# The gated layer of a graph network: sums of scaled messages in float32r, split in a high part and a rest

## The chip, the cores and the metric

One core of a Trainium2 chip runs the whole program. The metric is the device time of one execution in microseconds (us), the median of three runs.

## The reference, cut to what matters

A graph has 3125 nodes with 96 features and 100,000 edges, sorted by their target `dst`. Four layers follow one another, each on a normalised and rectified copy of the features: a power iteration, three graph convolutions, a message layer and a gated layer. The change touches the last one alone:

```python
edge_input = jnp.concatenate([x[src], edge_attr], axis=-1)
messages = _gelu(edge_input @ mW1 + mb1) @ mW2 + mb2
gates = jax.nn.sigmoid(_gelu(edge_input @ gW1 + gb1) @ gW2 + gb2)
aggregated = jax.ops.segment_sum(messages * gates, dst, num_segments=x.shape[0])
combined = jnp.concatenate([x, aggregated], axis=-1)
update = _gelu(combined @ uW1 + ub1) @ uW2 + ub2
h = x + update          # then a layer norm with ln_g and ln_b
```

## The kernel before

The first three layers (counts of edges as a dense matrix, power iteration, convolutions, message layer) are the same before and after. The message layer (`message_layer`, L721 to L891) is of use for comparison: it gathers rows of 96 features in the same way as the gated layer gathers rows of 192.

The gated layer (`gated_layer`) first multiplies the node features by the node halves of `mW1` and `gW1` and stores the result, 3125 rows of 192 numbers, in a table in memory (`first_rows`). Then it goes through the edges in 98 groups of 1024: 128 partitions, and `GT` = 8 edges in each. The second matrix of the messages is moved behind the sum over edges: what is summed are 96 GELU outputs and a column of ones (`passed`, 97 columns), each times its gate.

There is no planner: each engine has its own program, written out over 98 groups, and semaphores order them. For each group:

- POOL (L996) issues eight indirect DMAs, one for each of the eight columns of edges. Each reads 128 indices (`src_i`) and fetches 128 rows of the table into `rows`, a ring of 7 groups. POOL waits (`rows_used`) only for a slot of the ring.
- SP loads the edge features (`edge`, 3 slots); PE multiplies them by the edge halves of the first matrices (`mix_edges`, L1171), a group ahead.
- DVE adds the products to the gathered rows (`add_edges`, L1062). ACT takes the GELU of the gate half (L1014, `gated`) and of the message half (L1017, `passed`).
- DVE multiplies by `gW2` (L1068) and adds up (L1071); ACT takes a tanh of half of that (L1022, `gate`). The sigmoid is half of this tanh plus one half.
- For each step of 64 target nodes that the group's edges reach (`group_steps` reads from a table in SBUF which steps; nearly always there is one, in all 99), DVE adds the sums of an earlier step to `aggT` (`add_total`, L1079), compares targets with node numbers (L1096) and multiplies the outcome by tanh plus one (L1098). PE multiplies: the 97 columns of `passed` are the weights, the 64 columns of `onehot` move, eight matmuls added up in one of two banks (L1182).

DVE's order is one of turns. In turn g it adds the edges of group g, sums the gates of group g - 1 and makes the one-hot matrices of group g - 2:

```python
for turn in range(NG + 2):
    if turn < NG:
        add_edges(turn)
    if 0 < turn <= NG:
        sum_gates(turn - 1)
    if turn > 1:
        steps = make_onehots(turn - 2)
```

ACT's turn g has the GELUs of group g and the gate of group g - 1, so the gate that `make_onehots` needs was opened one turn earlier. PE mixes the edges of group g + 1 and sums group g - 2. After the last group, PE, ACT and DVE compute the update from `aggT` (L1197 to L1208), and DVE the layer norm.

## Time and profile before

| what | value |
|---|---|
| median of 3 runs | 4011.79 us (4011.43 to 4013.28) |
| the profiled execution | 4009.6 us |
| its span, first to last instruction | 4007.9 us |
| busy: PE, DVE, POOL, ACT | 2437.9, 1719.5, 1512.3, 575.9 us |
| gathers of the gated layer (L996) | 784, 757.7 us busy, 966 ns each |

Times in the rows are microseconds from the start of the span unless marked ns. PE is TensorE (PEld its weight loads), DVE VectorE, ACT ScalarE, POOL GpSimd, SP the queue of plain DMAs. A matmul on float32 data is recorded as two instructions. "Issue" is idle time in which an engine waited for nothing that the profile shows.

### The profile page before, as it was taken

How to read it: one execution, taken by the hardware profiler on the slowest of the kernel's cores; microseconds unless marked ns; L12 is line 12 of the kernel's file. 1: busy time of each engine (PE TensorE's matmuls, PEld its weight loads, DVE VectorE, ACT ScalarE, POOL GpSimd, SP SyncE). 2: the span in 40 equal slices, each digit the busy share in tenths (PEclk: the TensorE clock that was granted, in tenths of full speed). 3: DMA queues.
4: the chain of work that ended last, by engine and by line, in shares of the span. 5: the costliest groups of instructions: out<-in, count | busy, mean ns of one | idle time of the engine just before them, and what ended most of it. 6: DMA issues, size and time to landing. Idle time of an engine off the chain costs nothing. (4 is left out here: it accounts for less than half of the span.)

```text
span 4007.9 us, 55232 instructions
## 1 busy us (share of the span) xinstructions
PE 2437.9 (61%) x16327; PEld 1738.7 (43%) x16328; DVE 1719.5 (43%) x3403; ACT 575.9 (14%) x943; POOL 1512.3 (38%) x1593
## 2 busy tenths in 40 slices
PE   4776666799999969972222222223455675666754
PEld 1111111399999967752222222223334443444432
DVE  6777777753333363331111111111345555555553
ACT  0011222240000040000000000000011111111110
POOL 0000000000000000006777777776177777777760
PEclk9667778789999979985555555555577668776775
DMA  0000000000000000003333333332133333333320
GB/s 24 0 0 0 0 0 0 1 3 2 2 2 2 1 4 1 1 10 106 79 79 79 79 79 79 79 79 47 55 90 91 91 91 91 91 90 91 91 70 12
DMA packets 107960, 179.54 MB, mean 45 GB/s; under 512 B 41060, under 2 KB 69273, under 8 KB 107771
## 3 DMA queue, kind: packets, MB, share of 16 engines
q0 software_dynamic: 62720, 115.71, 11.8%
q1 hardware_dynamic: 45050, 61.19, 5.2%
q8 instruction: 134, 2.20, 0.2%
q14 instruction: 56, 0.45, 0.0%
HBM read 171.98 MB, written 4.80 MB: 44 GB/s over the span
## 5 line engine op out<-in xcount | busy, mean ns | idle before, releaser
L996 POOL DMA_INDIRECT gate_rows<-first_rows,gate_src_i x784 | 757.7, 966 | 276.4 <-issue 238.5
L780 POOL DMA_INDIRECT msg_rows<-h_rows,msg_src_i x784 | 740.3, 944 | 256.9 <-issue 238.6
L868 PE MATMUL msg_sums<-msg_onehot,msg_rows 128*96 128x64 f32 x1584 | 276.5, 369 | 726.2 <-DVE msg_onehot L827 726.2
L770 POOL IOTA msg_iota<- 128x3189 f32 x1 | 2.8, 2801 | 1787.1 <-POOLq L581 1787.1
L868 PEld LDWEIGHTS msg_sums<-msg_onehot,msg_rows 128*96 128x96 f32 x1584 | 260.8, 278 | 741.8 <-issue 741.8
L373 PE MATMUL cnt_sums<-dense_work 128*128 x1096 | 442.2, 497 | 205.0 <-DVE dense_work L322 153.7
L513 PE MATMUL hop_sums<-dense_work,dense_counts 125*128 125x192 f16 x6250 | 522.7, 248 | 16.7 <-DVE dense_t L475 8.7
L513 PEld LDWEIGHTS hop_sums<-dense_work,dense_counts 125*128 125x128 f16 x6250 | 519.5, 98 | 19.7 <-DVE dense_t L475 9.5
L1182 PE MATMUL gate_sums<-gate_onehot,gate_passed 128*97 128x64 f32 x1584 | 252.6, 343 | 356.4 <-DVE gate_onehot L1098 356.4
L1171 PE MATMUL gate_sums<-gate_we,gate_edge 128*128 128x256 f32 (+1 forms) x784 | 418.1, 700 | 21.7 <-DVE gate_rows L1062 16.5
L1182 PEld LDWEIGHTS gate_sums<-gate_onehot,gate_passed 128*97 128x97 f32 x1584 | 234.9, 252 | 440.5 <-DVE gate_onehot L1098 440.5
L322 DVE TENSOR_SCALAR dense_work<-dense_work,cnt_key,cnt_start_at 128x500 f16 x1096 | 400.1, 408 | 0.0
L1062 DVE TENSOR_TENSOR gate_rows<-gate_rows,gate_sums 128x1536 f32<-128x1536 f32 x98 | 171.9, 1754 | 452.1 <-DMA gate_rows<-first_rows,gate_src_i 452.1
L373 PEld LDWEIGHTS cnt_sums<-dense_work 128*128 x1096 | 110.4, 101 | 526.8 <-issue 483.0
L818 DVE TENSOR_TENSOR msg_rows<-msg_rows,msg_edge 128x768 f32<-128x768 f32 x98 | 94.0, 959 | 445.0 <-DMA msg_rows<-h_rows,msg_src_i 445.0
L1171 PEld LDWEIGHTS gate_sums<-gate_we,gate_edge 128*128 128x128 f32 x784 | 218.9, 294 | 146.9 <-issue 116.4
L318 DVE TENSOR_TENSOR dense_work<-dense_work 128x256 f16 x548 | 160.3, 292 | 195.6 <-issue 163.9
L707 PE MATMUL conv_sums<-dense_work,dense_counts 125*128 125x288 bf16 x1875 | 236.9, 291 | 7.9 <-DVE dense_t L641 7.9
L795 ACT ACTIVATE msg_rows<-msg_rows 128x768 f32<-128x768 f32 x98 | 82.6, 843 | 916.4 <-DVE msg_rows L818 916.4
L707 PEld LDWEIGHTS conv_sums<-dense_work,dense_counts 125*128 125x128 f16 x1875 | 186.4, 100 | 58.2 <-DVE dense_t L641 8.6
L475 DVE TENSOR_REDUCE dense_t<-hop_sums 125x384 f32<-125x768 f32 (+1 forms) x70 | 61.0, 871 | 327.5 <-PE hop_sums L513 327.5
L1014 ACT ACTIVATE gate_gated<-gate_rows 128x768 f32<-128x768 f32 x98 | 82.7, 843 | 807.8 <-DVE gate_rows L1062 807.8
(217 smaller groups left out, 2009.0 us busy)
## 6 DMA issues: line engine op xcount, KB each, us to landing
msg_edge<-edges SPq DMA_DIRECT2D x98, 384.0 KB, 3.1
msg_rows<-h_rows,msg_src_i POOLq DMA_INDIRECT x784, 2.5
gate_edge<-edges SPq DMA_DIRECT2D x98, 128.0 KB, 2.1
gate_rows<-first_rows,gate_src_i POOLq DMA_INDIRECT x784
first_rows<-gate_first SPq DMA_DIRECT2D x6, 375.0 KB
all_x<-x SPq DMA_DIRECT2D x1, 1171.9 KB
h_rows<-all_h SPq DMA_DIRECT2D x1, 1171.9 KB
out<-all_x SPq DMA_DIRECT2D x1, 1171.9 KB
```

The source lines that it names most:

```text
L318: nc.vector.tensor_tensor(near[:, bass.ds(s & 1, 1), :].rearrange("p a (c i) -> p (a c) i", i=2), pairs2, src_n[:, bass.ds(tile, 2)].unsqu ...
L322: nc.vector.tensor_scalar(hot[:, bass.ds(s & 1, 1), i, 0:WIN * NT].rearrange("p a c -> p (a c)"), iota, key[:, bass.ds(tile + i, 1)], star ...
L373: end_of_pair = nc.tensor.matmul(sums[:, b, 0:WIN * NT], near[:, bass.ds(s & 1, 1), :].rearrange("p a (c i) -> p i (a c)", i=2)[:, i, :], ...
L513: last = nc.tensor.matmul(sums[:, g0 + i, 0:2 * D], counts[0:NP, at:at + 128], half[frm][:, k, :], start=(k == 0), stop=(k == NT - 1))
L707: last = nc.tensor.matmul(sums[:, 4 * (q % 2) + i, 0:3 * D], counts[0:NP, at:at + 128], parts[:, j, :], start=(j == 0), stop=(j == NT - 1))
L780: nc.gpsimd.indirect_dma_start(out=rows[:, r, k, :], out_offset=None, in_=table, in_offset=bass.IndirectOffsetOnAxis(ap=src_i[:, at:at + 1 ...
L818: nc.vector.tensor_tensor(rows[:, r, :, :], rows[:, r, :, :], edge[:, r, :, :], ALU.add).then_inc(added, 1)
L868: last = nc.tensor.matmul(sums[0:D, 0, 0:SPAN], rows[:, group % RING, k, :], onehot[:, k, :], start=(k == 0), stop=(k == GT - 1))
L996: nc.gpsimd.indirect_dma_start(out=rows[:, r, k, :], out_offset=None, in_=table, in_offset=bass.IndirectOffsetOnAxis(ap=src_i[:, at:at + 1 ...
L1062: nc.vector.tensor_tensor(to, to, products, ALU.add).then_inc(added, 1)
L1171: last = nc.tensor.matmul(sums[:, bank, to:to + end - frm], edge[:, group % SLOTS, half, :], we[:, frm:end], start=True, stop=True)
L1182: last = nc.tensor.matmul(total[group % LAG], passed[:, group % KEPT, k, :], onehot[:, group % LAG, k, :], start=(k == 0), stop=(k == GT - 1))
```

## The change

The gate no longer scales the one-hot matrix, but the messages. ACT makes the gate itself (half of the tanh plus one half), scales each of the eight 97-column rows by it (`scaled`), and copies the result to float32r (`parts`, index 0), which keeps the high part of each number. DVE subtracts that from `scaled` and writes the rest, also as float32r (`split_rows`, index 1). DVE's comparison writes `onehot` directly in float32r, with no multiplication behind it, and into one buffer instead of two.

On PE the roles are exchanged: the 64 columns of `onehot` are the weights, and the 194 columns of both parts move; one group of eight matmuls gives 64 nodes by 2 x 97 sums in one bank (`total`). DVE adds the two halves (`collect`, a reduction over pairs), PE transposes the result into another bank (`turn_total`, `total_T`), and DVE adds it to `aggT` (`add_turned`). At a step, DVE adds the sums of two steps before, collects those of the step before, and compares. `passed` goes from six buffers to two, since PE no longer reads it.

```diff
--- before.py
+++ after.py
@@ -41,6 +41,7 @@
 GROUPS = [(m, min(4, NT - m)) for m in range(0, NT, 4)]
 
 F32 = mybir.dt.float32
+F32R = mybir.dt.float32r
...
@@ -896,10 +897,14 @@
         dst_f = m.sb("dst_f", [EP, ET], F32)
         iota = m.sb("iota", [EP, N + SPAN], F32)
         rows = m.sb("rows", [EP, RING, GT, 2 * D], F32)
-        onehot = m.sb("onehot", [EP, LAG, GT, SPAN], F32)
+        onehot = m.sb("onehot", [EP, GT, SPAN], F32R)
+        scaled = m.sb("scaled", [EP, 2, GT, D + 1], F32)
+        parts = m.sb("parts", [EP, 3, GT, 2, D + 1], F32R)
+        whole = m.sb("whole", [SPAN, D + 1], F32)
+        half = m.sb("half", [EP, 1], F32)
         table = nc.dram_tensor("first_rows", [N, 2 * D], F32, kind="Internal").ap()
         edge = m.sb("edge", [4 * DE, SLOTS, 2, EP], F32)
-        passed = m.sb("passed", [EP, KEPT, GT, D + 1], F32)
+        passed = m.sb("passed", [EP, 2, GT, D + 1], F32)
         gated = m.sb("gated", [EP, 2, GT, D], F32)
         gate = m.sb("gate", [EP, 3, GT], F32)
         aggT = m.sb("aggT", [D + 1, N + SPAN], F32)
@@ -922,7 +927,8 @@
         hid = m.sb("hid", [D, 4 * NP], F32)
         t = m.sb("t", [NP, NT, D], F32)
         sums = m.ps("sums", [128, 8, BANK], F32)
-        total = [sums[0:D + 1, b, 0:SPAN] for b in (6, 7)]
+        total = sums[0:SPAN, 6, 0:2 * (D + 1)]
+        total_T = sums[0:D + 1, 7, 0:SPAN]
...
@@ -984,6 +992,7 @@
                            allow_small_or_imprecise_dtypes=True).then_inc(made, 1)
             nc.gpsimd.memset(aggT[:, :], 0.0).then_inc(made, 1)
             nc.gpsimd.memset(passed[:, :, :, D:D + 1], 1.0).then_inc(made, 1)
+            nc.gpsimd.memset(half[:, :], 0.5).then_inc(made, 1)
...
@@ -1012,16 +1021,28 @@
                 if group >= 2:
                     act.wait_ge(gate_sum, group - 1)
                 nc.scalar.activation(gated[:, group % 2, :, :], r[:, :, D:2 * D], ACT.Gelu).then_inc(gate_in, 1)
-                if group >= KEPT:
-                    act.wait_ge(group_done, group - KEPT + LAG + 1)
-                nc.scalar.activation(passed[:, group % KEPT, :, 0:D], r[:, :, 0:D], ACT.Gelu).then_inc(rows_used, 1)
+                nc.scalar.activation(passed[:, group % 2, :, 0:D], r[:, :, 0:D], ACT.Gelu).then_inc(rows_used, 1)
 
             def open_gates(group):
 
+                now = gate[:, group % 3, :]
                 act.wait_ge(gate_sum, group + 1)
-                nc.scalar.activation(gate[:, group % 3, :], gate[:, group % 3, :], ACT.Tanh, scale=0.5,
-                                     bias=gb2_sb[:, 0:1]).then_inc(gate_out, 1)
-
+                nc.scalar.activation(now, now, ACT.Tanh, scale=0.5, bias=gb2_sb[:, 0:1]).then_inc(gate_tanh, 1)
+                act.wait_ge(gate_tanh, group + 1)
+                nc.scalar.activation(now, now, ACT.Identity, scale=0.5, bias=half[:, 0:1]).then_inc(gate_out, 1)
+                act.wait_ge(gate_out, group + 1)
+                act.wait_ge(rows_used, group + 1)
+                if group >= 2:
+                    act.wait_ge(split, group - 1)
+                for k in range(GT):
+                    nc.scalar.activation(scaled[:, group % 2, k, :], passed[:, group % 2, k, :], ACT.Copy,
+                                         scale=now[:, k:k + 1]).then_inc(gate_scaled, 1)
+                act.wait_ge(gate_scaled, GT * (group + 1))
+                if group >= 3:
+                    act.wait_ge(parts_free, group - 1)
+                nc.scalar.activation(parts[:, group % 3, :, 0, :], scaled[:, group % 2, :, :], ACT.Copy).then_inc(sent, 1)
+
+            act.wait_ge(made, 4)
             for turn in range(NG + 1):
                 if turn < NG:
                     activate(turn)
@@ -1040,7 +1061,7 @@
         def _(dve):
             link = Chain(dve, chain)
             dve.wait_ge(loaded, 16 * LOADS)
-            dve.wait_ge(made, 3)
+            dve.wait_ge(made, 4)
             link(nc.vector.tensor_scalar(gb2_sb[:, :], gb2_sb[:, :], 0.5, None, ALU.mult))
             link(nc.vector.tensor_copy(dst_f[:, :], dst_i[:, :]))
             for q, (m0, n) in enumerate(GROUPS):
@@ -1070,52 +1091,58 @@
                 dve.wait_ge(weighed, group + 1)
                 nc.vector.reduce_sum(gate[:, group % 3, :], values, AX).then_inc(gate_sum, 1)
 
-            def add_total(slot, nth):
-
-                to = aggT[:, bass.ds(within(nc, dve.snap(stretch[slot]), N), SPAN)]
-                upto = dve.snap(due[slot])
+            def split_rows(group):
+
+                high, low = (parts[:, group % 3, :, i, :] for i in range(2))
+                dve.wait_ge(sent, group + 1)
+                nc.vector.tensor_tensor(low, scaled[:, group % 2, :, :], high, ALU.subtract).then_inc(split, 1)
+
+            def add_turned(at, nth):
+
+                to = aggT[:, bass.ds(within(nc, at, N), SPAN)]
                 dve.wait_ge(step_added, nth)
-                dve.wait_ge(step_summed, upto)
-                nc.vector.scalar_tensor_tensor(out=to, in0=total[slot], scalar=0.5, in1=to,
-                                               op0=ALU.mult, op1=ALU.add).then_inc(step_added, 1)
+                dve.wait_ge(step_turned, nth)
+                nc.vector.tensor_tensor(to, to, total_T, ALU.add).then_inc(step_added, 1)
+
+            def collect(nth):
+
+                dve.wait_ge(step_summed, nth)
+                dve.wait_ge(step_added, nth + 1)
+                nc.vector.reduce_sum(whole[:, :], total.rearrange("p (i d) -> p d i", i=2), AX).then_inc(collected, 1)
 
             def make_onehots(group):
-
-                slot = group % LAG
-                dve.wait_ge(gate_out, group + 1)
                 begin, end, base = group_steps(nc, g, mybir.EngineType.DVE, group)
                 with dve.Fori(begin, end) as step:
-                    add_total(slot, step + 1)
+                    nth = dve.snap(step + 1)
+                    add_turned(dve.snap(older), nth)
+                    collect(nth)
                     at = within(nc, base + (step - begin) * SPAN, N)
-                    dve.reg_mov(stretch[slot], at)
-                    dve.reg_mov(due[slot], step + 2)
+                    dve.reg_mov(older, dve.snap(newer))
+                    dve.reg_mov(newer, at)
                     nodes = iota[:, bass.ds(at, SPAN)].unsqueeze(1).to_broadcast([EP, GT, SPAN])
                     targets = dst_f[:, group * GT:(group + 1) * GT].unsqueeze(2).to_broadcast([EP, GT, SPAN])
-                    open_by = gate[:, group % 3, :].unsqueeze(2).to_broadcast([EP, GT, SPAN])
-                    hot = onehot[:, slot, :, :]
-                    nc.vector.tensor_tensor(hot, nodes, targets, ALU.is_equal).then_inc(onehot_made, 1)
-                    dve.wait_ge(onehot_made, step + 1)
-                    nc.vector.scalar_tensor_tensor(out=hot, in0=open_by, scalar=1.0, in1=hot,
-                                                   op0=ALU.add, op1=ALU.mult).then_inc(onehot_ready, 1)
-                dve.sem_inc(group_done, 1)
+                    dve.wait_ge(split, group + 1)
+                    nc.vector.tensor_tensor(onehot[:, :, :], nodes, targets, ALU.is_equal).then_inc(onehot_ready, 1)
+                dve.sem_inc(parts_free, 1)
                 return end
 
-            stretch = [dve.alloc_register(f"stretch{i}") for i in range(LAG)]
-            due = [dve.alloc_register(f"due{i}") for i in range(LAG)]
-            for slot in range(LAG):
-                dve.reg_mov(stretch[slot], N)
-                dve.reg_mov(due[slot], 1)
-                link(nc.vector.memset(total[slot], 0.0))
+            older, newer = dve.alloc_register("older"), dve.alloc_register("newer")
+            dve.reg_mov(older, N)
+            dve.reg_mov(newer, N)
+            link(nc.vector.memset(total, 0.0))
+            link(nc.vector.memset(total_T, 0.0))
             for turn in range(NG + 2):
                 if turn < NG:
                     add_edges(turn)
                 if 0 < turn <= NG:
                     sum_gates(turn - 1)
                 if turn > 1:
+                    split_rows(turn - 2)
                     steps = make_onehots(turn - 2)
-            for i in range(LAG):
-                add_total((NG + i) % LAG, steps + (1 + i))
-            dve.wait_ge(step_added, steps + (1 + LAG))
+            add_turned(dve.snap(older), steps + 1)
+            collect(steps + 1)
+            add_turned(dve.snap(newer), steps + 2)
+            dve.wait_ge(step_added, steps + 3)
             dve.sem_inc(all_summed, 1)
             for q, (m0, n) in enumerate(GROUPS):
                 v = t[:, m0:m0 + n, :]
@@ -1137,6 +1164,7 @@
         def _(pe):
             pe.sem_inc(step_summed, 1)
             pe.sem_inc(step_added, 1)
+            pe.sem_inc(step_turned, 1)
             pe.wait_ge(loaded, 16 * LOADS)
 
             def first_rows(q):
@@ -1172,24 +1200,33 @@
                                             we[:, frm:end], start=True, stop=True)
                 last.then_inc(edge_mixed, 1)
 
+            def turn_total(step):
+
+                nth = pe.snap(step + 1)
+                pe.wait_ge(collected, nth)
+                pe.sem_inc(turning, 1)
+                nc.tensor.transpose(total_T, whole[:, :], g["ident"][0:SPAN, 0:SPAN]).then_inc(step_turned, 1)
+                return nth
+
             def sum_messages(group):
                 begin, end, _ = group_steps(nc, g, mybir.EngineType.PE, group)
-                pe.wait_ge(rows_used, group + 1)
                 with pe.Fori(begin, end) as step:
-                    pe.wait_ge(step_added, step + 2)
-                    pe.wait_ge(onehot_ready, step + 1)
+                    nth = turn_total(step)
+                    pe.wait_ge(onehot_ready, nth)
                     for k in range(GT):
-                        last = nc.tensor.matmul(total[group % LAG], passed[:, group % KEPT, k, :],
-                                                onehot[:, group % LAG, k, :],
+                        last = nc.tensor.matmul(total, onehot[:, k, :],
+                                                parts[:, group % 3, k, :, :].rearrange("p i d -> p (i d)"),
                                                 start=(k == 0), stop=(k == GT - 1))
                     last.then_inc(step_summed, 1)
+                return end
 
             mix_edges(0)
             for turn in range(NG + 2):
                 if turn + 1 < NG:
                     mix_edges(turn + 1)
                 if turn > 1:
-                    sum_messages(turn - 2)
+                    steps = sum_messages(turn - 2)
+            turn_total(steps)
             pe.wait_ge(all_summed, 1)
             for q, (m0, n) in enumerate(GROUPS):
                 if q:
```

## Rows read from the trace of the kernel before

**Rows 1.** The page: the chain by line, and the two groups of gathers.
```profile
POOL gate_rows L996 19%; DMA first_rows<-gate_first 1%; PE gate_sums L1208 0%; PE gate_sums L1200 0%; PE gate_sums L1197 0%; PE gate_sums L1202 0%; PE gate_sums L1182 0%; SPq L956 0%; ACT gate_hid L1034 0%; DMA gate_rows<-first_rows,gate_sr
...
L996 POOL DMA_INDIRECT gate_rows<-first_rows,gate_src_i x784 | 757.7, 966 | 276.4 <-issue 238.5
L780 POOL DMA_INDIRECT msg_rows<-h_rows,msg_src_i x784 | 740.3, 944 | 256.9 <-issue 238.6
```

**Rows 2.** Timeline of one period: start us, duration us, instruction [idle before it].
```profile
3398.96 0.95 POOL L996 DMA_INDIRECT gate_rows<-first_rows,gate_src_i  x1 [0.30 <-issue]
...
3401.61 1.76 DVE L1062 TENSOR_TENSOR gate_rows<-gate_rows,gate_sums 128x1536 f32<-128x1536 f32 x1 [4.30 <-DMA gate_rows<-first_rows,gate_src_i]
3402.71 0.94 POOL L996 DMA_INDIRECT gate_rows<-first_rows,gate_src_i  x1 [0.30 <-issue]
...
3403.28 0.95 DVE L1068 TENSOR_TENSOR gate_gated<-gate_gated,gate_gw 128x768 f32<-128x768 f32 x1
...
3403.96 1.10 POOL L996 DMA_INDIRECT gate_rows<-first_rows,gate_src_i  x1 [0.30 <-issue]
...
3404.27 0.95 DVE L1071 TENSOR_REDUCE gate_gate<-gate_gated 128x8 f32<-128x768 f32 x1
...
3405.36 0.94 POOL L996 DMA_INDIRECT gate_rows<-first_rows,gate_src_i  x1 [0.30 <-issue]
3405.56 0.22 DVE L1079 SCALAR_TENSOR_TENSOR gate_aggT<-gate_sums,gate_aggT 97x64 f32 x1 [0.34 <-ACT gate_gate L1022]
3405.92 0.69 DVE L1096 TENSOR_TENSOR gate_onehot<-gate_iota,gate_dst_f 128x512 f32<-128x512 f32 x1
3406.61 0.94 POOL L996 DMA_INDIRECT gate_rows<-first_rows,gate_src_i  x1 [0.30 <-issue]
3406.65 0.69 DVE L1098 SCALAR_TENSOR_TENSOR gate_onehot<-gate_gate,gate_onehot 128x512 f32<-128x512 f32 x1
```

**Rows 3.** Timeline at three other places: a DVE instruction and the gather inside it.
```profile
2914.90 0.95 DVE L1068 TENSOR_TENSOR gate_gated<-gate_gated,gate_gw 128x768 f32<-128x768 f32 x1
...
2915.33 1.35 POOL L996 DMA_INDIRECT gate_rows<-first_rows,gate_src_i  x1 [0.30 <-issue]
...
2415.23 0.96 DVE L818 TENSOR_TENSOR msg_rows<-msg_rows,msg_edge 128x768 f32<-128x768 f32 x1 [4.87 <-DMA msg_rows<-h_rows,msg_src_i]
2416.03 0.98 POOL L780 DMA_INDIRECT msg_rows<-h_rows,msg_src_i  x1 [0.30 <-issue]
...
3049.99 0.69 DVE L1096 TENSOR_TENSOR gate_onehot<-gate_iota,gate_dst_f 128x512 f32<-128x512 f32 x1 [0.52 <-issue]
3050.31 1.20 POOL L996 DMA_INDIRECT gate_rows<-first_rows,gate_src_i  x1 [0.30 <-issue]
```

**Rows 4.** Groups by line and form, gated layer: count, busy us, mean ns, idle before.
```profile
L1171 PE MATMUL gate_sums<-gate_we,gate_edge 128*128 128x512 f32 x392 | 300.5, 860 | 21.7 <-DVE gate_rows L1062 16.5 <-DVE gate_first L1051 5.2
L1182 PE MATMUL gate_sums<-gate_onehot,gate_passed 128*97 128x64 f32 x1584 | 252.6, 343 | 356.4 <-DVE gate_onehot L1098 356.4
...
L1171 PE MATMUL gate_sums<-gate_we,gate_edge 128*128 128x256 f32 x392 | 154.9, 539 | 0.0
...
L1014 ACT ACTIVATE gate_gated<-gate_rows 128x768 f32<-128x768 f32 x98 | 82.7, 843 | 807.8 <-DVE gate_rows L1062 807.8
...
L1022 ACT ACTIVATE gate_gate<-gate_gate,gate_gb 128x8 f32<-128x8 f32 x98 | 29.5, 301 | 30.9 <-DVE gate_gate L1071 30.9
L1079 DVE SCALAR_TENSOR_TENSOR gate_aggT<-gate_sums,gate_aggT 97x64 f32 x101 | 22.7, 225 | 40.6 <-ACT gate_gate L1022 33.6 <-PE gate_sums L1182 6.0 <-issue 0.9
L1149 PE MATMUL gate_sums<-gate_wh,gate_hT 96*125 96x192 f32 x50 | 14.0, 440 | 3.2 <-DVE gate_first L1051 3.2
```

**Rows 5.** Timeline from the last landing to the update's first matmul.
```profile
3890.92 1.75 DVE L1062 TENSOR_TENSOR gate_rows<-gate_rows,gate_sums 128x1536 f32<-128x1536 f32 x1 [5.88 <-DMA gate_rows<-first_rows,gate_src_i]
...
3900.67 2.87 PE L1182 MATMUL gate_sums<-gate_onehot,gate_passed 128*97 128x64 f32 x16 [1.10 <-DVE gate_onehot L1098]
...
3911.72 1.98 PE L1197 MATMUL gate_sums<-gate_aggT,gate_mw 97*96 97x500 f32 x2 [0.55 <-DVEq L1119]
```

More of the change, by code:

```diff
@@ L934, in gated_layer @@
         gate_in = m.sem("gate_in"); weighed = m.sem("weighed"); gate_sum = m.sem("gate_sum")
-        gate_out = m.sem("gate_out"); group_done = m.sem("group_done")
-        onehot_made = m.sem("onehot_made"); onehot_ready = m.sem("onehot_ready")
+        gate_out = m.sem("gate_out"); parts_free = m.sem("parts_free")
+        gate_tanh = m.sem("gate_tanh"); gate_scaled = m.sem("gate_scaled"); sent = m.sem("sent"); split = m.sem("split")
+        turning = m.sem("turning"); collected = m.sem("collected"); step_turned = m.sem("step_turned")
+        onehot_ready = m.sem("onehot_ready")
         step_summed = m.sem("step_summed"); step_added = m.sem("step_added"); all_summed = m.sem("all_summed")
```

## The prediction

> **What bounds the kernel now.** I read the profile's page first: the chain that ended last runs for 19% of the span on one line, POOL's gathers L996 [rows 1]. That line has 784 instructions of 966 ns, and nearly all the idle time between them is "issue", 0.30 us each: POOL waits for nobody. The gated layer is therefore as long as its gathers, 784 of them one after the other, and the rest of it hides behind them as long as nothing makes a gather late. The line of the message layer L780 is the same instruction with the same "issue" gap, but 944 ns [rows 1]. So in the gated layer something already costs 22 ns x 784 = 17 us, and I looked for it next.
>
> The timeline of one period shows it [rows 2]. I call the eight gathers of a group 0 to 7. Gather 7 of a group starts at 3398.96, its rows land and DVE starts L1062 at 3401.61, 2.65 later; from there on everything DVE does stands at fixed distances behind gather 7. The gathers take 0.94 or 0.95 us, but the one that starts at 3403.96 takes 1.10; a period is thus 8 x (0.95 + 0.30) + 0.15 = 10.15 us. At that moment DVE is in L1068, the multiplication of two tiles in SBUF, from 3403.28. The gather that starts at 3402.71, in the middle of L1062 (one operand in PSUM), is not late.
>
> Three pairs from elsewhere give the law [rows 3]. L1068 at 2914.90, gather at 2915.33, 0.43 later, takes 1.35, which is 0.40 too long; L818 in the message layer at 2415.23, gather 0.80 later, 0.98, 0.035 too long; the gather of rows 2 is 0.68 later and 0.155 too long. Offset and delay sum to 0.835 each time. For L1096, of 512 elements and also with two SBUF inputs, 0.32 + 0.255 = 0.575. So a gather that starts while DVE reads two operands from SBUF is held until that reading ends, 0.115 before the recorded end. A gather that has already started is not held, nor does it hold DVE: the one at 3406.61 has its usual length although L1098, with two SBUF inputs, starts 0.04 after it and takes its usual 0.69.
>
> **The Trainium skill on this.** The page "SBUF — State Buffer", section Who interferes with whom, says that a DVE instruction with two SBUF inputs contends with a GpSimd instruction that reads SBUF, that a reduction does not, and that the later of the two blocks fully. The trace agrees (0.155 us behind L1068), except that the hold ends 0.115 before the recorded end; by the Trainium skill's "whole instruction" the first stall below would be 0.73 instead of 0.61 and the sum about 11 us longer.
>
> **The change, part by part.**
>
> *DVE, first half of a turn.* L1062, L1068 and L1071 stay where they are, so the 0.155 behind L1068 stays.
>
> *DVE, new: the subtraction that splits the rows.* It is a tensor_tensor with two SBUF inputs, 128x776, right after L1071. Its length is that of L1068 (768 elements, 0.95). Its condition, the copy of the high part by ACT, was met a turn ago: ACT does it after L1071 of the turn before (below). So it starts like L1068 behind L1062: 3401.61 + 1.76 - 3403.28 = 0.09 before the recorded end of its forerunner [rows 2]. That is 3404.27 + 0.95 - 0.09 = 3405.13. Gather 4 starts at 3405.36, 0.23 later, so it is held 0.835 + 0.01 (eight elements more) - 0.23 = **0.61 us**. Gather 5 moves from 3406.61 to 3407.22. Bounds: nothing, if the subtraction starts after the gather (0.2 or more later than worked out); 0.70, if it comes 0.09 earlier.
>
> *DVE, second half.* Before, L1079 starts 3405.56 - 3404.27 = 1.29 after L1071. The waits put this down to ACT's gate, but that gate belongs to a group that ACT opened a turn earlier; it is the loading of the step numbers and the entry into the loop, which begins when the last instruction ahead has started. In the new order the subtraction stands there, so the first addition starts at 3405.13 + 1.29 = 3406.42. It takes what L1079 takes, 0.22 [rows 4], and has one operand in PSUM: it holds nothing. The collecting reduction waits for it, 0.26 later, 3406.68. The register work between L1079 and L1096 is 3405.92 - 3405.56 = 0.36; the new loop moves as many registers, so the comparison starts at 3407.04, if the reduction (194 elements from PSUM, between the 0.22 for 64 elements and the 0.95 of L1071 for 768, near the lower) is not longer than that. The comparison has two SBUF inputs and reads 0.575, until 3407.62. Gather 5, at 3407.22, is held **0.40 us**. The start of the subtraction cancels here (both follow it), the register work does not: with 0.15 more of it the gather is ahead and the stall nil; with less it grows, to 0.53 at most. Bounds 0 and 0.53. I take 0.40, from the rows.
>
> *DVE, removed:* L1098, 0.69 [rows 2], and the factor in L1079. No gather started in its reading time in the period shown, so it gives nothing back. DVE's sum per turn goes from 1.76 + 0.95 + 0.95 + 0.22 + 0.69 + 0.69 = 5.3 to about 6.0 of more than 10: no bound by itself.
>
> *ACT, new per group:* one 8-element activation (0.30 like L1022), eight scaled copies of 97 columns and one copy of 776 (0.84 like L1014) [rows 4]. A scaled copy of 97 columns lies between L1022's 0.30 and that plus 0.07 (97 of the 768 columns that L1014 moves in less than 0.84, less a start): about 2.4 to 3.0 for eight. With the two GELUs and the tanh, 5.7 to 6.3 us of ten. The chain starts at L1071's end, 3405.22, and ends by 3410, while the subtraction that needs it runs at 3405.13 + a period. The cover is some 5 us; gone, it would move the subtraction, and with it which gather is held. Should the new functions need table loads in each turn, which no row here shows, the same cover holds them.
>
> *PE:* before, per group, (300.5 + 154.9)/98 = 4.65 for the edges and 252.6/99 = 2.55 for the sums [rows 4]. The new eight matmuls move 194 columns instead of 64. Bounds: nothing, and two passes of L1149's kind (192 columns, 14.0/50 = 0.28 each), 8 x 0.56 = 4.5; one pass each, 2.2, is what I take. A transposition of 64 rows adds some 0.3. At most 9.5 of ten: hidden, and the edges are mixed a turn ahead of need. So the single precision format of the sums, whatever it saves on PE, is worth nothing in this stage.
>
> *The end.* From the last landing, 3890.92, to the first matmul of the update, 3911.72, are 20.80 us [rows 5]; here nothing hides. The last group has two steps. With m for the eight matmuls of one step, the new chain is: 6.1 for DVE's turn at the landing (1.75, 0.95, 0.95, then the subtraction and its step as above), 1.9 for the last L1068 and L1071, 3.5 for ACT's chain, 2.6 from the subtraction's start to the end of the comparison (1.29 + 0.26 + 0.36 + 0.69), m, 1.1 for collection and comparison of the second step, m, 1.3 for collection, transposition and addition: 16.5 + 2m. m was 2.87; 2.2 gives 20.9, no change. Zero would give -4; 4.5, with the wait of the step before, +7.
>
> *The sum.* The subtraction runs in turns 2 to 99, and gathers are still issued until turn 96: 95 turns. 95 x (0.61 + 0.40) = 96 us. 4009.6 (the profiled execution, span 4007.9 with 1.7 around it, 2.2 below the median shown) + 96 + 0 = **4106 us**, slower by 2.4%.
>
> **The rivals.**
>
> A, the forecast: both stalls. Own range: 0.40 varies from 0.2 to 0.53, 0.61 by 0.05, the end from -4 to +7: 4082 to 4126. Chance 0.60.
>
> B, only the subtraction stalls a gather, since the comparison starts behind gather 5. For it: a margin of 0.15 us in register work. Against: the count of registers is the same. 4009.6 + 95 x 0.61 = 4068, with the same spreads 4058 to 4080. Chance 0.20.
>
> C, not slower: the subtraction starts 0.2 us later than worked out (from 3405.33 on) and gather 4 has been served by then, or an instruction of this form holds nothing. Then DVE's new work is free, and 4009.6 + (-4 to +7) = 4006 to 4017. Against the first: nothing stands between L1071 and the subtraction but a condition long met. Against the second: three instructions of this form hold a gather [rows 3]. Chance 0.10. The Trainium skill speaks for the second as well as against it: the same section of "SBUF — State Buffer" reports that a copy stalled DMA and a tensor_tensor did not, and infers that writing descriptors needs only the write interface; by that L1068 could not have cost the 0.155 us that it does.
>
> D, PE becomes the bound: if a new matmul costs three times the old pair, as its columns (8 x 194 against 8 x 64), 4.65 + 3.03 x 2.55 = 12.4 us a group, 98 x 2.25 = +220, 4230. Chance 0.05. The remaining 0.05 is for what I have not seen, on either side.
>
> **How the numbers follow.** What counts as a change here is 0.2%, 8 us. Slower: A, B, D and 0.02: 0.87. Within: C, 0.10. Faster: 0.03, for an end shortened past 8 us. The range takes in A and B, 4058 to 4128.
>
> **What would show it.** Right: L996's mean rises from 966 to about 1090 ns (96 us over 784), with gathers 4 of about 1.55 us and 5 of about 1.35 beside the 1.10 of gather 3; the period is about 11.2 instead of 10.15; the subtraction starts 0.23 ahead of gather 4; PE's busy time falls or stays, and nobody waits for it longer. Wrong: gathers 4 of 0.95 (C), or idle time of POOL put down to ACT or DVE, which would mean that the ring of rows has become the bound.

## The result, and the profile after

| kernel | median us | against before, 95% interval |
|---|---|---|
| before | 4012.1 (4011.4 to 4013.3, 6 runs) | |
| after | 4066.6 (4064.7 to 4067.7, 6 runs) | 1.0135 [1.0122, 1.0148] |

The change costs 54.5 us. The time lies inside the range of 4058 to 4128, but 39 us short of the 4106 forecast and below the 4082 to 4126 given for rival A, which was the forecast. The page of the kernel after, first the chain by line, then the two groups of gathers (count, busy us, mean ns, idle before):

```profile
POOL gate_rows L1005 20%; DMA first_rows<-gate_first 1%; PE gate_sums L1245 0%; PE gate_sums L1237 0%; PE gate_sums L1234 0%; PE gate_sums L1239 0%; SPq L964 0%; PE gate_sums L1217 0%; ACT gate_hid L1055 0%; DMA gate_rows<-first_rows,gate_s
...
L1005 POOL DMA_INDIRECT gate_rows<-first_rows,gate_src_i x784 | 815.7, 1040 | 277.0 <-issue 238.5
L781 POOL DMA_INDIRECT msg_rows<-h_rows,msg_src_i x784 | 740.8, 945 | 256.2 <-issue 238.6
```

L1005, which was L996 [rows 1], takes 815.7 us instead of 757.7: +58.0, and 58.0/95 = 0.61 us a turn. Its idle time is what it was, "issue". The message layer's gathers (L781, which was L780) have not moved. So the loss lies in gathers that last longer, and none of it in a wait of POOL for somebody: 95 gathers start in the new subtraction and are in sum 58.1 us longer than 0.945 each. One period of the timeline, to be laid beside [rows 2] (start us, duration us):

```profile
3397.21 1.75 DVE L1083 TENSOR_TENSOR gate_rows<-gate_rows,gate_sums 128x1536 f32<-128x1536 f32 x1 [5.09 <-DMA gate_rows<-first_rows,gate_src_i]
...
3398.89 0.95 DVE L1089 TENSOR_TENSOR gate_gated<-gate_gated,gate_gw 128x768 f32<-128x768 f32 x1
...
3399.55 1.11 POOL L1005 DMA_INDIRECT gate_rows<-first_rows,gate_src_i  x1 [0.30 <-issue]
...
3400.74 0.96 DVE L1098 TENSOR_TENSOR gate_parts<-gate_scaled,gate_parts 128x776 fp32r<-128x776 f32 x1
...
3400.96 1.56 POOL L1005 DMA_INDIRECT gate_rows<-first_rows,gate_src_i  x1 [0.30 <-issue]
...
3401.62 0.21 DVE L1105 TENSOR_TENSOR gate_aggT<-gate_aggT,gate_sums 97x64 f32 x1
...
3402.20 0.69 DVE L1125 TENSOR_TENSOR gate_onehot<-gate_iota,gate_dst_f 128x512 fp32r<-128x512 f32 x1
...
3402.82 0.95 POOL L1005 DMA_INDIRECT gate_rows<-first_rows,gate_src_i  x1 [0.30 <-issue]
...
3403.80 0.85 ACT L1043 ACTIVATE gate_parts<-gate_scaled 128x776 fp32r<-128x776 f32 x1
...
3408.03 1.75 DVE L1083 TENSOR_TENSOR gate_rows<-gate_rows,gate_sums 128x1536 f32<-128x1536 f32 x1 [5.13 <-DMA gate_rows<-first_rows,gate_src_i]
```

The gather at 3399.55 lies in L1089 and takes 1.11 (before: 1.10). The next one, at 3400.96, is new: it starts 0.22 behind the subtraction L1098 and takes 1.56. Behind it the comparison L1125 starts at 3402.20; its reading ends 0.575 later, at 3402.78, and the gather at 3402.82 has its usual 0.95. It is so in 93 of 95 turns; in the other two the gather starts within the reading, 0.23 and 0.26 behind L1125, and takes 1.28 and 1.26. From L1083 to L1083 it is 10.82 us. ACT's copy of the high part (L1043) ends at 3404.65, 7 us ahead of the subtraction that needs it, that of the next turn. What ACT and PE do in the stage (count, busy us, mean ns):

```profile
L1038 ACT ACTIVATE gate_scaled<-gate_passed,gate_gate 128x97 f32<-128x97 f32 x784 | 219.7, 363 | 3.2
...
L1217 PE MATMUL gate_sums<-gate_parts,gate_onehot 128*64 128x194 f32 x792 | 153.7, 372 | 22.2 <-DVE gate_onehot L1125 22.2
```

Eight scaled copies are 8 x 219.7/784 = 2.2 us. PE's eight matmuls take 153.7/99 = 1.55 us a step, where the sixteen instructions of L1182 took 2.55 [rows 4]. The end, from the last landing to the first matmul of the update:

```profile
3948.23 1.75 DVE L1083 TENSOR_TENSOR gate_rows<-gate_rows,gate_sums 128x1536 f32<-128x1536 f32 x1 [6.47 <-DMA gate_rows<-first_rows,gate_src_i]
...
3954.81 0.85 ACT L1043 ACTIVATE gate_parts<-gate_scaled 128x776 fp32r<-128x776 f32 x1
...
3955.70 0.97 DVE L1098 TENSOR_TENSOR gate_parts<-gate_scaled,gate_parts 128x776 fp32r<-128x776 f32 x1
...
3956.91 0.22 DVE L1105 TENSOR_TENSOR gate_aggT<-gate_aggT,gate_sums 97x64 f32 x1 [0.24 <-issue]
...
3958.74 0.85 ACT L1043 ACTIVATE gate_parts<-gate_scaled 128x776 fp32r<-128x776 f32 x1
...
3961.00 0.97 DVE L1098 TENSOR_TENSOR gate_parts<-gate_scaled,gate_parts 128x776 fp32r<-128x776 f32 x1
...
3966.91 1.98 PE L1234 MATMUL gate_sums<-gate_aggT,gate_mw 97*96 97x500 f32 x2 [0.54 <-DVEq L1146]
```

It is 18.68 us, where it was 20.80 [rows 5]. So +58.0 for the gathers and -2.1 for the end, 55.9; the spans differ by 4062.1 - 4007.9 = 54.2. The other 1.7 us lie outside both.

### The profile page after: what moved, and what is told of

Its sections match the earlier page's. It is cut to its first block and busy times, and to the rows that moved or that the text cites. A ratio compares the mean times of both kernels' runs of the same rounds, so it can differ in the third digit from the quotient of the medians.

```text
span 4062.1 us, 55224 instructions
## 1 busy us (share of the span) xinstructions
PE 2379.8 (59%) x15635; PEld 1658.7 (41%) x15636; DVE 1761.5 (43%) x3502; ACT 908.4 (22%) x1923; POOL 1570.7 (39%) x1594
## 5 line engine op out<-in xcount | busy, mean ns | idle before, releaser
L1005 POOL DMA_INDIRECT gate_rows<-first_rows,gate_src_i x784 | 815.7, 1040 | 277.0 <-issue 238.5
L781 POOL DMA_INDIRECT msg_rows<-h_rows,msg_src_i x784 | 740.8, 945 | 256.2 <-issue 238.6
L514 PEld LDWEIGHTS hop_sums<-dense_work,dense_counts 125*128 125x128 f16 x6250 | 521.0, 99 | 19.6 <-DVE dense_t L476 10.2
L1083 DVE TENSOR_TENSOR gate_rows<-gate_rows,gate_sums 128x1536 f32<-128x1536 f32 x98 | 171.9, 1755 | 515.8 <-DMA gate_rows<-first_rows,gate_src_i 505.6
L1208 PE MATMUL gate_sums<-all_ident,gate_whole 64*97 64x64 f32 x100 | 37.0, 370 | 450.1 <-DVE gate_whole L1111 450.1
L819 DVE TENSOR_TENSOR msg_rows<-msg_rows,msg_edge 128x768 f32<-128x768 f32 x98 | 94.0, 959 | 445.4 <-DMA msg_rows<-h_rows,msg_src_i 445.4
L1208 PEld LDWEIGHTS gate_sums<-all_ident,gate_whole 64*97 64x97 f32 x100 | 22.1, 221 | 534.8 <-issue 534.8
L1038 ACT ACTIVATE gate_scaled<-gate_passed,gate_gate 128x97 f32<-128x97 f32 x784 | 219.7, 363 | 3.2
```

Of the source, the lines that this page charges most:

```text
L514: last = nc.tensor.matmul(sums[:, g0 + i, 0:2 * D], counts[0:NP, at:at + 128], half[frm][:, k, :], start=(k == 0), stop=(k == NT - 1))
L781: nc.gpsimd.indirect_dma_start(out=rows[:, r, k, :], out_offset=None, in_=table, in_offset=bass.IndirectOffsetOnAxis(ap=src_i[:, at:at + 1 ...
L819: nc.vector.tensor_tensor(rows[:, r, :, :], rows[:, r, :, :], edge[:, r, :, :], ALU.add).then_inc(added, 1)
L1005: nc.gpsimd.indirect_dma_start(out=rows[:, r, k, :], out_offset=None, in_=table, in_offset=bass.IndirectOffsetOnAxis(ap=src_i[:, at:at + 1 ...
L1038: nc.scalar.activation(scaled[:, group % 2, k, :], passed[:, group % 2, k, :], ACT.Copy, scale=now[:, k:k + 1]).then_inc(gate_scaled, 1)
L1083: nc.vector.tensor_tensor(to, to, products, ALU.add).then_inc(added, 1)
```

## The experiments

The theory: a gather that starts while DVE reads two operands from SBUF is held until that reading ends, and nothing else in the change touches the gathers. Rivals: the additional work of DVE or ACT slows the gathers wherever it stands; the float32r format, or PE's reading of it, does; PE's time does. The first four ran on one chip, where the kernel before takes 4012.4.

**The subtraction 0.44 us later.** The subtraction in `split_rows` waits for one thing more; the step numbers are loaded ahead of it, so that only the place of the work changes (the parameters of `make_onehots`, which now takes them, are left out here):

```diff
+                dve.wait_ge(gate_tanh, min(group + 2, NG))
                 dve.wait_ge(sent, group + 1)
...
+                    which = group_steps(nc, g, mybir.EngineType.DVE, turn - 2)
                     split_rows(turn - 2)
-                    steps = make_onehots(turn - 2)
+                    steps = make_onehots(turn - 2, *which)
```

> The changed kernel, with the subtraction held back until ACT's tanh of the same turn is done (one more wait), and the step numbers loaded ahead of it. Nothing is left out of the computation. Theory (a gather that starts while DVE reads two SBUF operands is held): the subtraction starts some 0.46 us later, 0.23 behind the start of gather 4 instead of 0.23 ahead of it, and ends its reading 0.18 before gather 5; the comparison ends its reading 0.2 before gather 6. No gather but number 3 is held, L1005 falls from 1040 to about 966 ns, and the time to 4066.6 - 95 x 0.61 = 4008 to 4010. Rival 1 (DVE's or ACT's additional work slows the gathers by its amount, wherever it stands): the same instructions run, so 4066 stays. Rival 2 (the writing of float32r, or PE's reading of it): 4066 stays.

Measured: 4010.0, ratio to before 0.9995 [0.9986, 1.0005]. The page has L1005 and the timeline the turn:

```profile
L1005 POOL DMA_INDIRECT gate_rows<-first_rows,gate_src_i x784 | 757.1, 966 | 276.2 <-issue 238.5
```

```profile
3404.80 0.94 POOL L1005 DMA_INDIRECT gate_rows<-first_rows,gate_src_i  x1 [0.30 <-issue]
...
3405.03 0.97 DVE L1099 TENSOR_TENSOR gate_parts<-gate_scaled,gate_parts 128x776 fp32r<-128x776 f32 x1 [0.37 <-ACT gate_gate L1030]
...
3405.92 0.21 DVE L1106 TENSOR_TENSOR gate_aggT<-gate_aggT,gate_sums 97x64 f32 x1
3406.05 0.95 POOL L1005 DMA_INDIRECT gate_rows<-first_rows,gate_src_i  x1 [0.30 <-issue]
...
3406.51 0.69 DVE L1125 TENSOR_TENSOR gate_onehot<-gate_iota,gate_dst_f 128x512 fp32r<-128x512 f32 x1
```

The same instructions, one of them 0.23 behind the start of a gather instead of 0.22 ahead of it, and the loss is gone: gathers 4 and 5 of this turn take 0.94 and 0.95. The rival of amount and the rival of format both fall.

**One operand from PSUM.** The subtraction takes products of the edges in place of the high part, so this kernel leaves the rest of the split out:

```diff
...
+                b = 3 * ((group + 1) % 2)
+                other = sums[:, b:b + 3, :].rearrange("p b w -> p (b w)")[:, 0:GT * (D + 1)]
+                dve.wait_ge(edge_mixed, min(group + 4, NG))
                 dve.wait_ge(sent, group + 1)
-                nc.vector.tensor_tensor(low, scaled[:, group % 2, :, :], high,
+                nc.vector.tensor_tensor(low, scaled[:, group % 2, :, :], other.rearrange("p (k d) -> p k d", k=GT),
                                         ALU.subtract).then_inc(split, 1)
```

> The changed kernel, where the subtraction takes its second operand from PSUM (products of the edges that stand there) and not from SBUF: the same start, length and output, one SBUF input instead of two. The rest of the split is thereby not formed; the sums are of another second part. Theory (two SBUF inputs hold a gather): gather 4 takes 0.95 although the subtraction starts 0.23 ahead of it; time 4066.6 - 58 = 4008. Rival 1 (any DVE instruction of this length at this place holds it, or the writing does): 1.56 us per gather 4 and 4066 stay.

Measured: 4009.2, 0.9995 [0.9985, 1.0005].

```profile
3406.67 0.95 DVE L1101 TENSOR_TENSOR gate_parts<-gate_scaled,gate_sums 128x776 fp32r<-128x776 f32 x1
...
3406.89 0.94 POOL L1005 DMA_INDIRECT gate_rows<-first_rows,gate_src_i  x1 [0.30 <-issue]
```

The instruction is as long, writes the same float32r and starts as far ahead of the gather; with one SBUF input the gather takes 0.94. So the hold comes with the second SBUF operand. In the kernel after, 97 gathers start within the additions L1083, which read one operand from PSUM, and none of them takes more than 0.95.

**The comparison moved onto gather 5.** One more reduction, of a result that nobody reads, stands ahead of it (the buffer `spare` for it is left out here):

```diff
+                    nc.vector.reduce_sum(spare[:, :], dst_f[:, 0:300], AX)
                     dve.wait_ge(split, group + 1)
```

> The changed kernel with one more reduction on DVE (300 columns of one SBUF tile to one, a result that nobody reads) ahead of the comparison, some 0.33 us. Theory: the reduction itself has one input and holds nothing, but it moves the comparison from 0.62 us to some 0.29 ahead of gather 5, whose start now falls into the comparison's reading time: 0.575 - 0.29 = 0.28 us a turn, 95 x 0.28 = 27: about 4093, with gather 5 at some 1.23 us. Rival (the comparison's stall was missed because the comparison in float32r does not hold gathers): gather 5 stays at 0.95, 4066.

Measured: 4087.4, 1.0191 [1.0174, 1.0208], 21 us over the kernel after instead of the 27 expected.

```profile
3402.38 0.67 DVE L1127 TENSOR_TENSOR gate_onehot<-gate_iota,gate_dst_f 128x512 fp32r<-128x512 f32 x1
3402.68 1.19 POOL L1006 DMA_INDIRECT gate_rows<-first_rows,gate_src_i  x1 [0.30 <-issue]
```

The comparison starts 0.30 ahead of the gather and costs it 0.24, a little less than the law of L1096 gives (0.575 - 0.30 = 0.275); it holds a gather in 93 turns. So a comparison that writes float32r does hold a gather, and in the kernel after the stall was missed by 0.04 us, because the reading ended just ahead of the gather's start.

**Float32 instead of float32r.**

```diff
-        onehot = m.sb("onehot", [EP, GT, SPAN], F32R)
+        onehot = m.sb("onehot", [EP, GT, SPAN], F32)
...
-        parts = m.sb("parts", [EP, 3, GT, 2, D + 1], F32R)
+        parts = m.sb("parts", [EP, 3, GT, 2, D + 1], F32)
```

> The changed kernel with the parts and the one-hot matrix in float32 instead of float32r; all else stays (the high part is then the whole and the rest is zero). Theory: PE is hidden behind the gathers, so the eight matmuls of a step may cost two to four times as much and the stage stays as long; only the end behind the last landing grows, by two or three steps of some 2 to 4 us: 4070 to 4078. Rival (PE's time or its reading sets the period): the period grows from 10.8 us, by 98 times its growth, over 4100.

Measured: 4068.0, 1.0143 [1.0126, 1.016]: 1.4 above the kernel after, below the 4070 to 4078 expected. The end did grow:

```profile
3949.57 1.75 DVE L1083 TENSOR_TENSOR gate_rows<-gate_rows,gate_sums 128x1536 f32<-128x1536 f32 x1 [6.55 <-DMA gate_rows<-first_rows,gate_src_i]
...
3955.30 5.44 PE L1217 MATMUL gate_sums<-gate_parts,gate_onehot 128*64 128x194 f32 x16 [0.19 <-DVE gate_onehot L1125]
...
3974.39 1.08 PE L1234 MATMUL gate_sums<-gate_aggT,gate_mw 97*96 97x500 f32 x2 [0.54 <-DVEq L1146]
```

From landing to update 24.82 us, 6.1 more; one step's matmuls take up to 5.44. But the update behind it was 4.6 us shorter: from its first matmul to the layer norm 51.98 instead of 56.59. A view of windows shows what differs (us, busy PE, PEld, DVE, ACT, POOL, granted clock, DMA); first the kernel after, then this one, the first 20 us of the update:

```profile
3967.00:3987.00 20.00, 16.52 (x30) 6.38 (x30) 2.23 (x4) 3.09 (x5) 0.00 (x0) 0.50 0.00 0
```

```profile
3974.00:3994.00 20.00, 15.63 (x34) 5.78 (x34) 2.45 (x5) 3.49 (x6) 0.00 (x0) 0.69 0.00 0
```

The kernel after runs these 20 us at the lower level of PE's clock (granted 0.50, 1.2 GHz); here part of them runs at the full one (2.4 GHz), 0.69 in the mean. Ahead of the update, from the landing on, PE is busy for 15.44 of 24.82 us here, at a granted 0.79, and for 8.18 of 18.68 us in the kernel after, at 0.50. My expectation had left the clock out. In the stage itself neither PE's time nor the format matters: L1005 has 815.2 us here.

The next three ran on another chip, where the kernel before takes 4025.7; only ratios are compared with the others.

**Both instructions out of the way.** To the first experiment's edits:

```diff
-                dve.wait_ge(gate_in, group + 1)
+                dve.wait_ge(gate_in, min(group + 2, NG))
```

> The kernel of the first experiment (subtraction behind the tanh, step numbers loaded ahead), and also the multiplication by the second gate matrix held back until ACT's GELU of the same turn is done (the wait counts one group further). Nothing is left out. Theory: counted from gather 7, the multiplication then starts at 5.28 instead of 4.32, behind gather 3 at 5.0, and reads until 6.12, ahead of gather 4 at 6.25; the subtraction reads from 7.59 to 8.43, between gathers 5 (7.50) and 6 (8.75); the comparison from 9.07 to 9.65, ahead of gather 7 (10.0). No gather is held: L1005 falls to 945 ns, the period from 10.15 to 10.0 us, and the time by the 15 us that the holds of gather 3 sum to: 3994 to 3997, faster than both kernels. Margin at gather 5 only 0.09; if it is missed, 0.75 a turn is added, 4066. Rival (the 22 ns by which these gathers are longer than the message layer's come with their longer rows): 966 ns and 4010 stay.

Measured: 4015.7 against 4025.7, 0.9978 [0.9969, 0.9987]: faster than before by 10 us, which is less than the 15 to 18 expected.

```profile
3406.24 0.95 POOL L1005 DMA_INDIRECT gate_rows<-first_rows,gate_src_i  x1 [0.30 <-issue]
...
3406.59 0.96 DVE L1089 TENSOR_TENSOR gate_gated<-gate_gated,gate_gw 128x768 f32<-128x768 f32 x1 [0.91 <-ACT gate_gated L1023]
3407.49 0.95 POOL L1005 DMA_INDIRECT gate_rows<-first_rows,gate_src_i  x1 [0.30 <-issue]
...
3408.75 0.95 POOL L1005 DMA_INDIRECT gate_rows<-first_rows,gate_src_i  x1 [0.30 <-issue]
3408.90 0.97 DVE L1099 TENSOR_TENSOR gate_parts<-gate_scaled,gate_parts 128x776 fp32r<-128x776 f32 x1 [0.37 <-ACT gate_gate L1030]
...
3410.00 0.95 POOL L1005 DMA_INDIRECT gate_rows<-first_rows,gate_src_i  x1 [0.30 <-issue]
...
3410.38 0.69 DVE L1125 TENSOR_TENSOR gate_onehot<-gate_iota,gate_dst_f 128x512 fp32r<-128x512 f32 x1
...
3411.25 0.95 POOL L1005 DMA_INDIRECT gate_rows<-first_rows,gate_src_i  x1 [0.30 <-issue]
```

Every one of DVE's three reads (L1089, L1099, L1125) stands between two gathers, and the gathers shown take 0.95. In the sum 747.0 us remain where 784 x 0.945 would be 741: in 15 turns rows land late, and a gather is held. So what the gathers of the kernel before had over those of the message layer were holds, and not the price of their longer rows.

**The wait without the earlier loading.**

```diff
+                dve.wait_ge(gate_tanh, min(group + 2, NG))
                 dve.wait_ge(sent, group + 1)
```

> The kernel of the first experiment without the earlier loading of the step numbers: the one wait for the tanh is the only edit to the changed kernel. Nothing is left out. Theory (the loading runs ahead only while the subtraction's condition is already met; behind a wait it begins at the subtraction's start): the first addition starts 1.21 us behind the subtraction instead of 0.88, the comparison 0.34 later than in the first experiment, and its reading reaches 0.1 past the start of gather 6: 95 x 0.1 = 9 us more than the first experiment, 4019. Rival (the loading always runs under the reduction ahead): 4010 as in the first experiment.

Measured: 4036.5, 1.0026 [1.0015, 1.0037]; by the ratios some 12 us (0.31%) above the first experiment, where 9 were expected. The two ran on different chips, so the timeline is the better witness:

```profile
3407.98 0.97 DVE L1099 TENSOR_TENSOR gate_parts<-gate_scaled,gate_parts 128x776 fp32r<-128x776 f32 x1 [0.37 <-ACT gate_gate L1030]
...
3409.20 0.22 DVE L1106 TENSOR_TENSOR gate_aggT<-gate_aggT,gate_sums 97x64 f32 x1 [0.26 <-issue]
...
3409.80 0.69 DVE L1126 TENSOR_TENSOR gate_onehot<-gate_iota,gate_dst_f 128x512 fp32r<-128x512 f32 x1
...
3410.25 1.05 POOL L1005 DMA_INDIRECT gate_rows<-first_rows,gate_src_i  x1 [0.30 <-issue]
```

The first addition starts 1.22 behind the subtraction (0.89 in the first experiment), and the comparison now reads across the start of gather 6, which takes 1.05. It does so in 94 turns, 13.1 us in sum.

**The kernel before, with the later multiplication alone.** The one edit, in `sum_gates` of the kernel before:

```diff
-                dve.wait_ge(gate_in, group + 1)
+                dve.wait_ge(gate_in, min(group + 2, NG))
```

> The kernel before, unchanged but for the wait of the multiplication by the second gate matrix, which counts one group further, as in the experiment with both waits. Nothing is left out. Theory: gather 3 is no longer held (0.155 a turn), but everything behind moves with the multiplication by 0.96: the comparison (reading from 7.92 to 8.50 behind gather 7) falls between gathers 5 and 6, and the multiplication by the gate (from 8.65 to 9.23) falls on gather 6 at 8.75 and holds it 0.48: 95 x (0.48 - 0.155) = 31 us slower, 4043. Rival (a later multiplication only frees gather 3): 3997.

Measured: 4050.4, 1.0069 [1.0054, 1.0084], 25 us slower, where 31 were expected.

```profile
3415.93 0.69 DVE L1098 SCALAR_TENSOR_TENSOR gate_onehot<-gate_gate,gate_onehot 128x512 f32<-128x512 f32 x1
3416.03 1.40 POOL L996 DMA_INDIRECT gate_rows<-first_rows,gate_src_i  x1 [0.30 <-issue]
```

Gather 3 is free, and gather 6 pays: it starts 0.10 behind the multiplication by the gate and takes 1.40. The law holds in the kernel before too, with none of the new work. The profile also shows where the hold begins. Seven gathers start 0.01 to 0.044 us behind the recorded start of that multiplication and take 0.95; all 78 that start 0.046 to 0.17 behind it take 1.33 to 1.46. So an instruction whose recorded start is less than 0.045 us ahead of a gather does not hold it. The gathers of the message layer, in all the profiles, change over at the same 0.045.

## Why the prediction was right, and where it missed

*What bounds the kernel*: right. The stage is as long as POOL's gathers, and new work that lengthened none of them cost nothing (first experiment: 0.9995).

*The first stall*: right, in place, size and count. Forecast 0.61 for a subtraction 0.23 ahead of gather 4; found 0.22 and 0.61, and 95 x 0.61 = 58.0 us in L1005. The two experiments that move the subtraction or its operand show the cause. The section Who interferes with whom of the Trainium skill's "SBUF — State Buffer" holds with its sentence on two SBUF inputs; its inference that tensor_tensor spares DMA issued by GpSimd does not carry over to gathers that read their indices from SBUF (1.56 against 0.94 us for one operand's place). That the later of the two blocks fully, as I took from that section, holds here for the gathers alone: where the gather started first, DVE was not held (first experiment: 94 subtractions start behind a gather's start and take 0.97 to 0.98, against 0.96 in the kernel after).

*The second stall*: wrong, and it is most of the 39 us (95 x 0.40 = 38). The step that failed is the sentence that the loading of the step numbers "begins when the last instruction ahead has started". The trace shows the loading itself (L715 before, L716 after, 0.75 us). In the kernel before it starts 0.01 behind the start of the instruction ahead, L1071. In the kernel after it starts, in 96 of 98 turns, 0.85 ahead of the subtraction and so beside L1092: the subtraction's condition had long been met, and the loading did not wait for it to start. The addition then starts 0.88 behind the subtraction, not 1.29. In the last two turns (subtractions at 3955.70 and 3961.00) the loading starts 0.01 and 0.03 behind the subtraction's start, and the addition 1.21 and 1.24. With a wait put ahead of the subtraction the loading starts 0.01 behind it in 97 of 98 turns, and the addition 1.21 to 1.24 in 92. With the same wait and the loading moved ahead of it the addition is back at 0.89. I had read the 1.29 off a place where the instruction ahead had itself just been waited for, and had moved it to one where it had not. The comparison thus came 0.45 earlier (0.41 from the loading, 0.04 from the work between addition and comparison) and read to its end 0.04 ahead of gather 5.

For a stall of nil I had weighed only a comparison that comes later, behind the gather. By the same law an earlier comparison shortens the stall, and one that comes 0.40 earlier ends it; that side was missing. So it is luck that the time lies in the range: rival B gave it, 4068, for a reason that did not occur, as it had the comparison behind the gather, and it stands ahead. The spread of rival A was also added up too narrowly: with all its terms at their ends it is 4078 to 4130.

*The rest of DVE, ACT*: hidden, as said; the scaled copies take 2.2 us, below the 2.4 to 3.0 forecast, no table is loaded in a turn, and the chain is ready 7 us ahead where I took 5.

*PE*: hidden, as said. The eight matmuls take 1.55, where I took 2.2 and had as bounds nothing and 4.5.

*The end*: 18.68 against 20.9 forecast; no change forecast, -2.1 found. The matmuls were sized too long (m is 1.55, and 16.5 + 2m then gives 19.6), and the chain was not the one that I had added up: it is the last group but one that has two steps. While DVE and PE work on these, from 3955.70 to 3961.00, ACT finishes the last group (3959.59), 1.41 ahead of the subtraction that needs it. So ACT's 3.5 is hidden, and 5.30 for the two steps stands in the chain. That the sum comes so near is in part luck.

## What to carry to other kernels

Where POOL issues gathers back to back and they set the time, lay DVE's instructions with two SBUF operands beside the starts of the gathers: one that begins before a start (here by 0.045 us or more) costs the rest of its reading, one that begins just after costs nothing if its reading ends before the next start. Count only the work that stands there. What the engines did in between was free here, with DVE busy for 5.9 us and ACT for 5.4 us of a turn of 10.8. A wait on something that is finished at the right moment, or one operand in PSUM, takes the collision away; but all that follows on the engine moves too and can hit the next gather.

## What the runs showed of the hardware that I had not expected

Where nothing holds a gather, the phase between DVE and the gathers follows from how fast rows land, and that differed between the two chips. On the chip of the last three experiments the message layer, which no kernel here changes, has gathers of 969 ns (before: 944 [rows 1]); the page of the kernel with both edits:

```profile
L781 POOL DMA_INDIRECT msg_rows<-h_rows,msg_src_i x784 | 759.8, 969 | 256.8 <-issue 238.6
L1005 POOL DMA_INDIRECT gate_rows<-first_rows,gate_src_i x784 | 747.0, 953 | 275.4 <-issue 238.5
```

Its timeline in the message layer shows the reason. L819, the addition to the rows, starts in the median 2.51 us behind the start of its group's last gather, against 2.59 to 2.60 in the first four experiments. The second gather after that one starts 2.50 us behind it (2 x 1.25), so on this chip L819 starts close to the start of a gather, now behind it and now ahead: below by 0.07 us, and the gather takes 1.71. In this layer 37 gathers take more than 0.985 us, against 4 to 7 there.

```profile
2406.32 0.96 DVE L819 TENSOR_TENSOR msg_rows<-msg_rows,msg_edge 128x768 f32<-128x768 f32 x1 [4.43 <-DMA msg_rows<-h_rows,msg_src_i]
2406.39 1.71 POOL L781 DMA_INDIRECT msg_rows<-h_rows,msg_src_i  x1 [0.30 <-issue]
```

(969 - 944) ns x 784 = 19.6 us come from there. That is more than the 13.3 us by which the kernel before is longer on this chip (4025.7 against 4012.4); what is shorter there stays open, since no profile of that kernel was taken on it.

The margin of 0.04 us in the kernel after is of another kind. Gather 4 ends when the subtraction lets it go, so gather 5 follows the subtraction as the comparison does: the distance from the comparison's start to gather 5 is 0.600 to 0.626 us in 93 of 95 turns, while the time from a group's last gather to L1083 goes from 2.61 to 2.71 in the middle eight tenths of the turns.
